# Cross-attention and mixture of experts: SiLU on ScalarE, top-4 marking by replacement, router weights from tanh

**Profiler page.** One profiled execution on the slowest core, in us unless ns is written; L12 is line 12 of the kernel. 1 busy time (PEld: TensorE's weight loads), 2 busy tenths in 40 slices (PEclk: granted clock), 3 DMA queues, 4 the chain that ended last, 5 costly groups with the idle time before them and its releaser, 6 DMA issues.

```text
span 225.8 us, 4407 instructions
## 1 busy us (share of the span) xinstructions
PE 188.5 (84%) x1611; PEld 133.8 (59%) x1611; DVE 149.1 (66%) x429; ACT 92.4 (41%) x193; POOL 103.4 (46%) x129
## 2 busy tenths in 40 slices
PE   1594049999999899999939999899998999988771
PEld 1471013354353354379939999799994677755461
DVE  6866822467998989997999999998443333331233
ACT  2385646874663754333413223234233334432120
POOL 5575525936686587666473722254387100000000
PEclk9999656999999999999995599999999799996999
DMA  5848010008400000008997611010015999997105
GB/s 174 215 110 305 2 22 0 1 11 292 91 2 3 2 4 3 0 3 271 229 297 238 170 56 54 0 55 0 4 52 154 342 269 234 256 214 197 36 0 187
DMA packets 20541, 25.71 MB, mean 114 GB/s; under 512 B 3432, under 2 KB 16936, under 8 KB 20520
## 3 DMA queue, kind: packets, MB, share of 16 engines
q1 hardware_dynamic: 19048, 23.07, 36.9%
q0 software_dynamic: 384, 1.18, 1.7%
q10 hardware_dynamic: 1088, 1.18, 1.5%
HBM read 23.00 MB, written 2.23 MB: 112 GB/s over the span
## 4 chain that ended last, share of the span: by engine, by line
PE 58%; DVE 25%; issue 5%; ACT 3%; DMA 3%; POOL 2%; SPq 1%; DVEq 0%; POOLq 0%
PE bank L711 7%; PE bank L798 6%; PE bank L655 6%; PE bank L764 5%; PE bank L728 5%; PE bank L816 4%; PE bank L784 4%; PE bank L815 3%; PE bank L683 3%; PE bank L628 2%; DVE pick L1008 2%; DVE hf L1021 2%; DMA x_sb<-in_x_dram 2%; DVE hf L1019 2%; PE bank L752 2%
## 5 line engine op out<-in xcount | busy, mean ns | idle before, releaser
L1042 DVE SCALAR_TENSOR_TENSOR cc<-bank,dd 128x512 f32<-128x512 f32 x32 | 21.4, 688 | 15.3 <-ACT dd L551 15.1
L477 POOL TENSOR_TENSOR h_lo<-hf,h_hi 128x256 fp32r<-128x256 f32 (+1 forms) x24 | 20.7, 866 | 23.0 <-ACT h_hi L574 23.0
L551 ACT ACTIVATE dd<-bank 128x512 f32<-128x512 f32 x32 | 19.1, 596 | 29.0 <-PE bank L816 28.8
L454 POOL TENSOR_TENSOR rs<-ssq,mhalf 128x16 f32<-128x16 f32 x8 | 24.2, 3029 | 12.4 <-DVE ssq L1069 12.4
L711 PE MATMUL bank<-x2t_hi,wu_hi 128*128 128x256 f32 x80 | 24.2, 303 | 0.0
L711 PE MATMUL bank<-x2t_hi,wu_lo 128*128 128x256 f32 x80 | 23.5, 294 | 0.0
L711 PE MATMUL bank<-x2t_lo,wu_hi 128*128 128x256 f32 x80 | 23.5, 293 | 0.0
L544 ACT ACTIVATE hf<-bank 128x256 f32<-128x256 f32 (+1 forms) x24 | 9.1, 381 | 31.5 <-PE bank L711 26.2
L655 PE MATMUL bank<-qbd,ctxT 64*128 64x512 f32 x64 | 19.0, 672 | 0.0
L798 PE MATMUL bank<-y_hi,back 128*128 128x256 f32 x64 | 17.2, 302 | 1.2 <-DVE y_lo L1164 1.2
L728 PE MATMUL bank<-wd_hi,h_hi 128*128 128x256 f32 (+1 forms) x48 | 15.3, 319 | 3.4 <-POOL h_lo L477 3.4
(11 more groups left out here) (206 smaller groups left out, 474.8 us busy)
## 6 DMA issues: line engine op xcount, KB each, us to landing
we_up<-in_L_ffn_Wg_dram SPq DMA_DIRECT2D x8, 704.0 KB
we_up<-in_L_ffn_Wu_dram SPq DMA_DIRECT2D x8, 704.0 KB
we_dn<-in_L_ffn_Wd_dram SPq DMA_DIRECT2D x8, 704.0 KB
routed_rows<-x2w ACTq DMA_DIRECT2D x4, 288.0 KB, 2.8
x_sb<-in_x_dram SPq DMA_DIRECT2D x4, 256.0 KB, 4.7
ctx_sb<-in_ctx_dram SPq DMA_DIRECT2D x4, 256.0 KB, 3.5
out_dram<-x_sb SPq DMA_DIRECT2D x4, 256.0 KB, 2.8
stage_u<-in_L_ffn_Wsg_dram SPq DMA_DIRECT2D x1, 704.0 KB, 6.0
```

Of the source, the lines that this page charges most:

```text
L454: ins = pool.tensor_tensor(rs[:, k % 2, :], ssq[:, k % 2, :], mhalf[:, :], ALU.pow)
L477: pool.tensor_tensor(h_lo[0:w, m % NHL, :], hf[0:w, m % NHF, :], h_hi[0:w, m % NHL, :].bitcast(F32), ALU.subtract).then_inc(s["hlo_ready"], 1)
L551: act.activation(dd[:, n % RING, :, :], arg_ps[:, :].rearrange("p (h t) -> p h t", h=GH), ACT.Exp).then_inc(s["d_ready"], 1)
L1042: dve.scalar_tensor_tensor(cc[:, n % RING, :, :].rearrange("p h t -> p (h t)"), qk_ps[n % len(qk_ps)][:, :], float(DH) ** -0.5, dd[:, n % ...
```

**Old kernel.**

| | before |
|---|---|
| median time, 3 runs | 228.6 us (225.07 to 229.39) |
| time of the profiled execution | 227.5 us |
| span of the profiled execution | 225.8 us |
| TensorE busy | 188.5 us (84%) |
| VectorE busy | 149.1 us (66%) |
| GpSimd busy | 103.4 us (46%) |
| ScalarE busy | 92.4 us (41%) |
| mean DMA | 114 GB/s |
| shares of the chain that ended last | PE 58%, DVE 25%, issue 5%, ACT 3%, DMA 3% |

**Task.**

```python
# x: (4, 256, 256) = (B, S, H); 16 attention heads; NE = 32 experts, top K = 4
x = x + xattn(layernorm(x), ctx, ...)        # mLSTM attention with decay matrix
...
def ffn(hidden):                             # per batch: 256 tokens
    probs = softmax(x @ Wr)                  # 32 experts
    topw, topi = top_k(probs, 4)
    topw = topw / topw.sum(-1, keepdims=True)
    shared = silu(x @ Wsg) * (x @ Wsu) @ Wsd # width 704
    shared = shared * sigmoid(x @ Wse)
    ...                                      # at most 32 tokens go to an expert
    g = silu(einsum('ech,ehf->ecf', xe, Wg)) # width 176
    u = einsum('ech,ehf->ecf', xe, Wu)
    ye = einsum('ecf,efh->ech', g * u, Wd)
    ...                                      # weighted sum back onto the tokens
x = x + ffn(layernorm(x), ...)
```

**Modification.** SiLU is taken by ScalarE's own function in the shared part and in the experts, so that VectorE is left with one multiplication. The top four of a row are marked by replacing their values and comparing with the logits, instead of by indices and an equality table. ScalarE copies the logits out of PSUM. The softmax numerator e^z is computed as (1 + t) / (1 - t) with t = tanh(z / 2). The load into slot 4 waits for the last up product instead of the last down product.

```diff
@@ sync: loads of expert weights
-            sp.wait_ge(s["downf_done"], B * NF)
+            sp.wait_ge(s["up_ready"], B * NF)
             load_slot(4)
@@ scalar: shared part
-                act.activation(hf[0:w, m % NHF, :], up_bank(m)[0:w, 0:S], ACT.Tanh, scale=0.5).then_inc(s["th_ready"], 1)
+                act.activation(hf[0:w, m % NHF, :], up_bank(m)[0:w, 0:S], ACT.Silu).then_inc(s["silu_ready"], 1)
@@ scalar: routing
+                b = logit_steps.get(n)
+                if b is not None:
+                    act.wait_ge(s["logits_ready"], b + 1)
...
+                    act.activation(lg[:, :, :].rearrange("p i c -> p (i c)"), logit_ps[:, 0:TB * RC], ACT.Copy).then_inc(s["lg_ready"], 1)
...
-                        act.activation(ex[:, i, :], lg[:, i, 0:NE], ACT.Exp, bias=nmax[:, i:i + 1]).then_inc(s["ex_ready"], 1)
+                        act.activation(th[:, i, :], lg[:, i, 0:NE], ACT.Tanh, scale=0.5, bias=nmax[:, i:i + 1]).then_inc(s["ex_ready"], 1)
@@ scalar: experts
-                    act.activation(eth[:, :], eup_ps[:, 0:F], ACT.Tanh, scale=0.5).then_inc(s["eth_ready"], 1)
+                    act.activation(esilu[:, :], eup_ps[:, 0:F], ACT.Silu).then_inc(s["esilu_ready"], 1)
@@ vector: shared part
-                link(dve.scalar_tensor_tensor(h, h, 1.0, ps[0:w, 0:S], ALU.add, ALU.mult))
                 up = ps[w:2 * w, 0:S] if f == NF - 1 else ps[:, S:2 * S]
-                dve.scalar_tensor_tensor(h, h, 0.5, up, ALU.mult, ALU.mult).then_inc(s["h_ready"], 1)
+                dve.tensor_tensor(h, h, up, ALU.mult).then_inc(s["h_ready"], 1)
@@ vector: experts
-                link(dve.scalar_tensor_tensor(es1[:, :], eth[:, :], 1.0, eup_ps[:, 0:F], ALU.add, ALU.mult))
-                dve.scalar_tensor_tensor(eh[:, :], es1[:, :], 0.5, eup_ps[:, F:2 * F], ALU.mult, ALU.mult).then_inc(s["eh_ready"], 1)
+                dve.tensor_tensor(eh[:, :], esilu[:, :], eup_ps[:, F:2 * F], ALU.mult).then_inc(s["eh_ready"], 1)
@@ vector: routing
-                    link(dve.tensor_copy(lg[:, :, :].rearrange("p i c -> p (i c)"), logit_ps[:, 0:TB * RC]))
                     for i in range(TB):
                         ins = dve.max(m8[:, i, :], lg[:, i, 0:NE])
                     link(ins)
+                    dve.tensor_scalar(nmax[:, :], m8[:, :, 0], -0.5, None, ALU.mult).then_inc(s["nmax_ready"], 1)
+                    link(dve.memset(m8[:, :, TOPK:8], 3.0e38))
                     for i in range(TB):
-                        ins = dve.max_index(i8[:, i, :], m8[:, i, :], lg[:, i, 0:NE])
+                        ins = dve.match_replace(rest[:, i, :], m8[:, i, :], lg[:, i, 0:NE], -3.0e38)
                     link(ins)
-                    dve.tensor_scalar(nmax[:, :], m8[:, :, 0], -1.0, None, ALU.mult).then_inc(s["nmax_ready"], 1)
-                    link(dve.tensor_copy(i8f[:, :, :], i8[:, :, :]))
...
-                    for i in range(TB):
-                        ins = dve.tensor_tensor(eq4[:, i, :, :], expert_no[:, :].unsqueeze(2).broadcast_to([P, NE, TOPK]),
-                                                i8f[:, i, 0:TOPK].unsqueeze(1).broadcast_to([P, NE, TOPK]), ALU.is_equal)
-                    link(ins)
-                    link(dve.tensor_reduce(sel[:, :, :].rearrange("p i e -> p (i e)"), eq4[:, :, :, :].rearrange("p i e k -> p (i e) k"), AX.X, ALU.add))
-                    dve.tensor_copy(sel_b[:, b % 2, :, :], sel[:, :, :])
+                    link(dve.tensor_tensor(sel_b[:, b % 2, :, :], rest[:, :, :], lg[:, :, 0:NE], ALU.not_equal))
...
                     dve.wait_ge(s["ex_ready"], TB * (b + 1))
+                    link(dve.tensor_scalar(under[:, :, :], th[:, :, :], -1.0, 1.0, ALU.mult, ALU.add))
+                    link(dve.reciprocal(under[:, :, :], under[:, :, :]))
+                    link(dve.scalar_tensor_tensor(ex[:, :, :], th[:, :, :], 1.0, under[:, :, :], ALU.add, ALU.mult))
```

More of the change, by code:

```diff
@@ L97, in xattn_moe_kernel @@
         slot_no = place("slot_no", [P, CAP], BF16)
-        expert_no = place("expert_no", [P, NE], F32)
         row_no = place("row_no", [P, NT, 2], BF16)
@@ L107, in xattn_moe_kernel @@
         m8 = place("m8", [P, TB, 8], F32)
[L108 to L111, removed]
+        rest = place("rest", [P, TB, NE], F32)
+        th = place("th", [P, TB, NE], F32)
+        under = place("under", [P, TB, NE], F32)
         sel_b = place("sel_b", [P, 2, TB, NE], BF16)
@@ L177, in xattn_moe_kernel @@
         xeT = place("xeT", [P, 2, KC, P], F32)
-        eth = place("eth", [P, F], F32)
-        es1 = place("es1", [P, F], F32)
+        esilu = place("esilu", [P, F], F32)
         eh = place("eh", [P, F], F32)
@@ L207, in xattn_moe_kernel @@
                  "x_new ln2_stats ln2_rstd x2_ready st_ready state_ready x2t_ready x2hi_ready x2lo_ready logits_ready "
-                 "nmax_ready ex_ready sel_ready rw_ready excl_ready pick_ready idx_ready idx_added up_ready th_ready "
+                 "lg_ready nmax_ready ex_ready sel_ready rw_ready excl_ready pick_ready idx_ready idx_added up_ready silu_ready "
                  "h_ready hhi_ready hlo_ready downf_done base_ready wshared_ready wr_ready idx_int "
-                 "xet_ready xet_evac eup_ready eth_ready eh_ready eht_ready eht_evac edn_ready yhi_ready ylo_ready "
+                 "xet_ready xet_evac eup_ready esilu_ready eh_ready eht_ready eht_evac edn_ready yhi_ready ylo_ready "
                  "back_ready back_evac comb_done acc_ready final_ready wslot_ready gate_th weight_hi vmean_ready vb_ready").split()
@@ L408, in _ @@
             pool.iota(slot_no[:, :], [[1, CAP]], 0, 0, allow_small_or_imprecise_dtypes=True)
-            pool.iota(expert_no[:, :], [[1, NE]], 0, 0, allow_small_or_imprecise_dtypes=True)
             pool.iota(row_no[:, :, 0], [[0, NT]], 0, 1, allow_small_or_imprecise_dtypes=True)
@@ L535, in _, with shared_silu @@
             act.activation(wtnm[:, 0, :], ht_ps[:, 0:P], ACT.Copy).then_inc(s["wtnm_ready"], 1)
-            def shared_tanh(n):
+            def shared_silu(n):
                 b, f = ffn_at(n, 0)
@@ L564, in _ @@
                 if ffn_at(n, 0):
-                    shared_tanh(n)
+                    shared_silu(n)
                 bf_ = ffn_at(n, 1)
@@ L578, in _ @@
                     act.activation(x2t_hi[:, b, :, :], x2t_ps(b)[:, :].rearrange("p (c t) -> p c t", c=KC), ACT.Copy).then_inc(s["x2hi_ready"], 1)
+                b = logit_steps.get(n)
+                if b is not None:
+                    act.wait_ge(s["logits_ready"], b + 1)
+                    if b > 0:
+                        act.wait_ge(s["sel_ready"], b)
+                        act.wait_ge(s["ex_ready"], TB * b)
+                        act.wait_ge(s["gate_th"], b)
+                    act.activation(lg[:, :, :].rearrange("p i c -> p (i c)"), logit_ps[:, 0:TB * RC], ACT.Copy).then_inc(s["lg_ready"], 1)
                 b = routed(n, 1)
@@ L581, in _ @@
                     act.wait_ge(s["nmax_ready"], b + 1)
+                    if b > 0:
+                        act.wait_ge(s["rw_ready"], b)
                     for i in range(TB):
-                        act.activation(ex[:, i, :], lg[:, i, 0:NE], ACT.Exp, bias=nmax[:, i:i + 1]).then_inc(s["ex_ready"], 1)
+                        act.activation(th[:, i, :], lg[:, i, 0:NE], ACT.Tanh, scale=0.5, bias=nmax[:, i:i + 1]).then_inc(s["ex_ready"], 1)
                     act.activation(gate[:, TB * b:TB * b + TB], lg[:, :, NE], ACT.Tanh, scale=0.5).then_inc(s["gate_th"], 1)
@@ L735, in rows_T @@
                 if j == 0:
-                    pe.wait_ge(s["nmax_ready"], B)
+                    pe.wait_ge(s["lg_ready"], B)
                 else:
@@ L850, in _ @@
                     else:
-                        pe.wait_ge(s["nmax_ready"], b)
+                        pe.wait_ge(s["lg_ready"], b)
                     for i in range(TB):
@@ L1017, in shared_hidden @@
                 h = hf[0:w, m % NHF, :]
-                dve.wait_ge(s["th_ready"], m + 1)
-                link(dve.scalar_tensor_tensor(h, h, 1.0, ps[0:w, 0:S], ALU.add, ALU.mult))
+                dve.wait_ge(s["silu_ready"], m + 1)
                 up = ps[w:2 * w, 0:S] if f == NF - 1 else ps[:, S:2 * S]
-                dve.scalar_tensor_tensor(h, h, 0.5, up, ALU.mult, ALU.mult).then_inc(s["h_ready"], 1)
+                dve.tensor_tensor(h, h, up, ALU.mult).then_inc(s["h_ready"], 1)
             def expert_hidden(j):
@@ L1027, in expert_hidden @@
                 dve.tensor_reduce(wslot[:, j:j + 1], w4[:, j, :], AX.X, ALU.add).then_inc(s["wslot_ready"], 1)
-                dve.wait_ge(s["eth_ready"], j + 1)
-                link(dve.scalar_tensor_tensor(es1[:, :], eth[:, :], 1.0, eup_ps[:, 0:F], ALU.add, ALU.mult))
+                dve.wait_ge(s["esilu_ready"], j + 1)
                 if j > 0:
                     dve.wait_ge(s["eht_ready"], j)
-                dve.scalar_tensor_tensor(eh[:, :], es1[:, :], 0.5, eup_ps[:, F:2 * F], ALU.mult, ALU.mult).then_inc(s["eh_ready"], 1)
```

(26 more changed lines are left out.)

**After the run.** Run time went down by 3.6%.

| | before | after |
|---|---|---|
| median time, 4 runs each | 227.72 us (225.07 to 229.39) | 217.54 us (217.12 to 218.84) |
| ratio, 95% interval | | 0.964 [0.954, 0.973] |
| time of the profiled execution | 227.5 us | 217.29 us |
| span of the profiled execution | 225.8 us | 215.4 us |
| VectorE busy | 149.1 us (66%) | 139.5 us (65%) |

The account below looks back on a forecast made before the run. VectorE was taken to bound the stretch where the change acts, TensorE the rest. 228.6 - 5 (VectorE's chain) - 2 (load) = 221.6 us; with about 1 us for the shorter stall, 220.5 us, range 214 to 226 us.

Parts of the forecast that it names:

- its terms for the shared part: VectorE's chain of waits: 4.6 + 4.0 - 3.6 = 5 us saved; about 1 us more for TensorE's shorter stall.
- its term for the load: Experts: slot 4's load starts some 2.1 us earlier; 2 us counted back of TensorE's 3.5 us wait for late groups' weights.
- VectorE sets the pace of the shared part: From hidden values at 106.8 us to slot numbers at 145.2 us, waits run on VectorE; about 5 us net saved.
- the small operations that go: Routing: the logits copy, index conversions and mask's cast were let pay for the memset and a dearer reciprocal.
- the routing would be nearly a wash: Shared part's routing: equality tables (2.3 us) and sums (1.7 us) go; comparison and three passes per batch add 3.6 us.
- The 1 us for a shorter stall of TensorE at full clock: Start of the down products: TensorE should stall a little less, counted as about 1 us.
- In the experts VectorE's saved pass is off the chain: Experts: the saved pass is off the chain, since TensorE has other products there.
- The early load: Experts: slot 4's load starts some 2.1 us earlier, before the last 18 down products, loads behind following; 2 us back.
- The other side, tables reloaded at every alternation: ScalarE: SiLU/tanh reloads delay each hidden value a little over 1 us, ending near 234 us; slower by over 2%: 0.06.

**Why the prediction was right, and where its terms were off.**

The forecast was 220.5 us, 8 us faster; measured were 217.54 us, 10.2 us faster. The main causes are two, and they are of unlike kinds. About 5 us came from a load, the last edit of the change: with the wait of the slot 4 load put back alone, TensorE waited 5.4 us for expert weights and the experts took 53.0 instead of 47.3 us; with the early load alone in the kernel before, they took 47.5 instead of 52.5 us. About 4 us came from SiLU on ScalarE: with two VectorE passes put back in the shared part alone, it took 66.9 instead of 63.0 us. The remaining 1 to 2 us can't be assigned; the scatter of the start, below, is larger. That the sum came so near is in part luck: its terms for the shared part (5 us, and 1 us for a shorter stall of TensorE) were 2.2 us too large and its term for the load (2 us) 3.2 us too small.

**VectorE sets the pace of the shared part: right.** The stretch in which the chain of waits runs on VectorE, from the first hidden values to the last slot numbers, fell from 38.6 to 34.8 us, 3.8 us, where 5 us were forecast; with the two passes put back it was 38.6 us again. The table shows the terms (busy time in that stretch):

| VectorE | before | after |
|---|---|---|
| hidden values, first pass | 4.6 us | - |
| equality table and sums | 4.0 us | - |
| logits copy, index conversion, mask cast | 2.2 us | - |
| comparison, three tanh passes, memset | - | 6.0 us |
| one-hot table, five of its passes | 6.2 us | 7.0 us |

10.8 us go and 6.0 us come, and the one-hot table cost 0.8 us more, which leaves 4.0 us. The prediction had priced the comparison and the passes at 226 ns each, 3.6 us in all; they measured 306, 212, 553 and 395 ns in the mean, 5.8 us. Of these only the reciprocal is dear each time: its four passes took 552 to 553 ns, those of the comparison 209 to 583 ns and those of the last product 225 to 620 ns. The prediction let the small operations that go pay for the difference, and they did for the most part. That the routing would be nearly a wash (0.4 us) was right: with the new routing and the old hidden values the shared part was 66.9 us, before it was 66.8 us.

**The 1 us for a shorter stall of TensorE at full clock: not found.** TensorE's wait for `h_lo` ahead of the down products did fall, from 3.4 to 1.8 us, and its clock stayed at 1.00. But the shared part got shorter by 3.8 us, as much as VectorE's stretch in it, which leaves nothing for the stall.

**Of the 10 us of VectorE's 24 first passes only 4 us came out.** 11 of them (4.6 us) lay in the stretch where VectorE ended the waits; behind it (from 145 us on before, 140 us after) TensorE's products set the pace, and VectorE only waits longer.

**In the experts VectorE's saved pass is off the chain: right.** With the early load, the experts took 47.5 us with two passes and 47.3 us with one.

**The early load: right in mechanism, too small in size.** The step that failed is that the load of slot 4 "starts some 2.1 us earlier", which gave 2 us; the experts got 5.2 us shorter. The 2.1 us are a row of the chain, 18 matmuls of down products from 165.58 to 167.72 us, that was taken for the end of the down products. But the last two chunks of them, at 168.4 and 170.5 us, stand behind the first transposes and up products of the experts, and the load was issued at 171.43 us, 5.8 us after the last up product. Put right behind that product, it comes 6.1 us earlier against the first expert down product. It also saved more than the two waits: behind the wait of 2.06 us the next group's up product, transposes and first combining products took 5.05 us instead of 3.31 us, at a granted clock of 0.67 from 204.2 to 209.3 us. So 3.4 us of waits and 1.7 us of slow products make up the 5.2 us.

**The start: missing in the forecast, and rightly.** The first shared up product came 1.8 us earlier in the changed kernel's first profile. But with the same code it lay at 97.0, 98.4, 99.5, 100.0 and 102.0 us in five profiles. The code of the kernel before scattered as well, 98.8 and 96.8 us in two profiles. A VectorE pass in the gates that took 0.62 us in the first of the five and 2.05 us in the last (below) is 1.4 of the 5 us between them; where the start lay at 100.0 us it took 0.61 us, so most of the scatter stays unexplained.

**The other side, tables reloaded at every alternation: it didn't happen.** SiLU and tanh share a table: the changed kernel takes both in turn through all four batches and has four table loads, one more than before. A SiLU from PSUM cost what a tanh cost (median 384 and 383 ns). The Trainium skill, "ScalarE: Activation LUTs", section "What ACT_TABLE_LOAD costs", has ScalarE at the same rate for every function; by those two medians the trace agrees. With exponentials in place of tanh, eight more loads of 1283 ns appeared, and the shared part stayed at 63.1 us. So reloads between SiLU and the router's function, with VectorE freed of three passes, come nowhere near the 234 us that the forecast gave for this side; what eight reloads cost with the passes kept was not run.

**What stays open** is why the kernel before with only the load moved had a shared part of 69.9 us, 3.1 us more than the kernel before in its profile with the same instructions. Its trace shows the clock at 0.66 in 140 to 150 us, after a wait of TensorE of 2.7 us, and 1.8 of the 3.1 us fall behind that wait; why the wait came in one profile and not in the other was not tried. So the gain of the shared part may be more than 3.8 us in other executions, which no run here shows. ScalarE's copy of the logits was not tried alone either.

**What to carry to other kernels.**

Look at which event a weight load waits for, and when that event really falls in the program order of the engine that raises it: a load whose buffer is free after the last up product should not wait for the last down product, above all when the row of loads behind it ends up as waits of TensorE. Count a saved pass only in the stretch where its engine ends the waits: here 4 us of 10. When a function moves to another table, price both ways to keep or switch it: eight reloads on ScalarE and three passes on VectorE came out equal.

**What the runs showed of the hardware that was not expected.**

A low granted clock lay hidden where VectorE ended the waits and cost time where TensorE did. In the kernel before, TensorE had waited 3.4 us for `h_lo`, and from 118 to 129 us it was granted 0.56 (the busy columns are TensorE, weight loads, VectorE, ScalarE, GpSimd):

```profile
118.00:129.00 11.00, 10.88 (x58) 10.78 (x59) 10.31 (x39) 2.95 (x10) 5.74 (x9) 0.56 0.76 211
```

In steps of 1 us it was 0.50, the lower level of 1.2 GHz, from 120 to 129 us. VectorE was busy for 10.3 of the 11 us and stayed the end of the waits. Where the changed kernel had its two passes put back, the low clock came only later and for less long (0.50 from 133 to 139 us), and the shared part was as long, 66.9 beside 66.8 us. In the kernel before with only the load moved, 0.50 from 142 to 148 us fell on TensorE's own part of the chain, and the shared part took 69.9 us. The changed kernel's wait for `h_lo` was 1.8 us, and TensorE was granted 1.00 all through VectorE's stretch:

```profile
104.60:140.00 35.40, 30.46 (x281) 29.17 (x280) 32.67 (x123) 12.96 (x42) 16.82 (x19) 1.00 0.65 176
```

With exponentials in place of tanh that wait was 3.0 us, and the granted clock stayed at 1.00 as well.

A VectorE pass over 128x256 in the gates took 0.62 us in the changed kernel's first profile, where it had begun before GpSimd's copy `arg_r` of some 2 us, and 2.05 us in the second, where it began after it. In the first profile the next VectorE pass took 1.97 us instead, off the chain. The chains of the two:

```profile
18.57 0.62 DVE g L985
...
19.21 0.42 ACT nm L520
```

```profile
19.24 2.05 DVE g L985
...
21.32 0.42 ACT nm L520
```

The early load also has a price: the gathers of the experts' rows took 6.4 us (median) to land instead of 3.8 us, and 3.7 us with the load put back. With the early load it is 8.0 to 8.5 us from the last up product to the first expert down product, in six profiles, with the late one 7.7 us in two.
